# Three chunks of T[0] in one gather, and an earlier turn for the last batch's fourth product

**Trace summary.** The page is one execution under the profiler, slowest core; times in us unless marked ns, Lnnn a source line. Parts: engine busy times, 40 slices in busy tenths (PEclk is TensorE's granted clock), DMA queues, the critical chain, the costliest instruction groups (busy, mean ns, idle before and its releaser), DMA issues.

```text
span 58.7 us, 770 instructions; the slowest of 8 cores (56.3 to 58.7 us)
## 1 busy us (share of the span) xinstructions
PE 50.6 (86%) x246; PEld 39.1 (67%) x246; DVE 37.9 (65%) x73; ACT 27.4 (47%) x51; POOL 8.2 (14%) x14
## 2 busy tenths in 40 slices
PE   0999919929899999999999699999999993999910
PEld 0333307618588888888888388888877992999900
DVE  1030084027192693599906999999999999994720
ACT  2700362052550860770004999947999993004000
POOL 2027777773000000000000000000000000000000
PEclk9999999999999999999999999999999999999999
DMA  0277657999999999999999992069000004930893
GB/s 0 15 56 246 204 64 170 288 276 313 301 276 274 332 338 349 329 307 324 341 341 385 430 396 84 11 268 447 0 0 0 0 0 179 424 123 0 287 304 130
DMA packets 3428, 12.64 MB, mean 215 GB/s; under 512 B 480, under 2 KB 1504, under 8 KB 2528
## 3 DMA queue, kind: packets, MB, share of 16 engines
q1 hardware_dynamic: 2400, 8.26, 41.0%
q0 software_dynamic: 880, 4.19, 24.5%
q10 hardware_dynamic: 144, 0.13, 0.7%
HBM read 8.39 MB, written 4.19 MB: 214 GB/s over the span
## 4 chain that ended last, share of the span: by engine, by line
DMA 38%; ACT 16%; DVE 16%; PE 10%; POOL 9%; issue 4%
DMA t_in<-table,index 35%; POOL t_in L184 9%; ACT t_high L310 6%; ACT x_high L313 6%; DVE t_low L365 4%; DVE x_low L359 4%; PE y_sum L264 4%; DMA token<-tokens 4%; ACT x_in L306 3%; PE y_sum L268 3%; PE y_sum L266 3%; DVE sums L381 3%; DVE t_in L371 2%; DVE product L449 1%; ACT t_high L302 1%
## 5 line engine op out<-in xcount | busy, mean ns | idle before, releaser
L234 PE MATMUL y_sum<-x_high,t_high 128*128 128x512 f32 x44 | 12.0, 395 | 1.7 <-ACT t_high L285 1.2
L365 DVE TENSOR_TENSOR t_low<-t_in,t_high 128x512 fp32r<-128x512 f32 x12 | 8.3, 688 | 6.0 <-ACT t_high L285 4.5
L238 PE MATMUL y_sum<-x_high,t_low 128*128 128x512 f32 x44 | 11.8, 389 | 0.0
L242 PE MATMUL y_sum<-x_low,t_high 128*128 128x512 f32 x44 | 11.8, 389 | 0.0
L234 PEld LDWEIGHTS y_sum<-x_high,t_high 128*128 128x128 f32 x44 | 8.0, 188 | 4.4 <-issue 2.9
L359 DVE TENSOR_TENSOR x_low<-x_in,x_high 128x512 fp32r<-128x512 f32 x12 | 8.2, 691 | 3.9 <-ACT x_high L279 3.7
L302 ACT CAST t_high<-t_in 128x512 fp32r<-128x512 f32 x8 | 4.9, 618 | 10.3 <-DVE t_in L371 10.3
L238 PEld LDWEIGHTS y_sum<-x_high,t_low 128*128 128x128 f32 x44 | 8.3, 188 | 1.7
L242 PEld LDWEIGHTS y_sum<-x_low,t_high 128*128 128x128 f32 x44 | 8.3, 188 | 1.7
L279 ACT CAST x_high<-x_in 128x512 fp32r<-128x512 f32 x12 | 7.3, 617 | 4.4 <-DMA x_in<-x 4.4
L264 PE MATMUL y_sum<-x_high,t_low 128*128 128x256 f32 x28 | 8.1, 290 | 1.0 <-DVE product L449 0.9
(11 more groups left out here) (43 smaller groups left out, 41.8 us busy)
## 6 DMA issues: line engine op xcount, KB each, us to landing
out<-x_in SPq DMA_DIRECT2D x3, 1024.0 KB, 4.0
x_in<-x SPq DMA_DIRECT2D x4, 512.0 KB, 12.2
x_in<-x SPq DMA_DIRECT2D x2, 1024.0 KB, 17.9
out<-t_in SPq DMA_DIRECT2D x3, 256.0 KB, 2.3
out<-t_in SPq DMA_DIRECT2D x1, 128.0 KB, 2.3
out<-t_in ACTq DMA_DIRECT2D x1, 128.0 KB, 1.9
t_in<-table,index POOLq DMA_INDIRECT x7, 12.6
token<-tokens SPq DMA_DIRECT2D x1, 2.0 KB, 2.1
```

The costliest lines, as they stand in the source:

```text
L234: nc.tensor.matmul(tile(b, m), t_high[s][:, c, columns(m)], x_high[s][:, c], start=(c == 0), stop=False)
L238: nc.tensor.matmul(tile(b, m), t_low[s][:, c, columns(m)], x_high[s][:, c], start=False, stop=False)
L242: last = nc.tensor.matmul(tile(b, m), t_high[s][:, c, columns(m)], x_low[s][:, c], start=False, stop=(c == TILES - 1))
L365: nc.vector.tensor_tensor(t_low[s][:, c], t_in[b][:, c], t_high[s][:, c].bitcast(F32), ALU.subtract)._wait_ge(t_high_ready, b * TILES + c ...
```

**Timings so far.**

| What | Value |
|---|---|
| Median of 3 runs | 60.38 us (60.05 to 61.24) |
| The profiled execution's own time | 60.25 us |
| Its span in the trace (slowest core; all cores 56.3 to 58.7) | 58.7 us |
| Busy: TensorE, VectorE, ScalarE, GpSimd | 50.6, 37.9, 27.4, 8.2 us |
| TensorE waits: for the zeros, for t_high of batch 0 (L292, L285), for product_12 (L449), for x_high (L279) | 1.4, 1.3, 1.2, 0.9, 0.5 us |
| DMA moved from 8.8 us to 14.7 us (slices of 1.47 us) | 170, 288, 276, 313 GB/s |
| Granted TensorE clock | full in all slices |

**Task.**

```python
def reference(x, itok_B_1_98, L0_cond_T):     # x (32, 512, 512), T (100, 512, 512), float32
    Tb = T[itok_B_1_98 - 1]                   # one 512x512 matrix for each batch, by index
    return x + jnp.einsum('bij,bjk->bik', Tb, x)
```

**Modification.** Gather pieces of T[0]: chunk 0 alone as before, then chunks 1, 2 and 3 in one indirect DMA; there is one gather less, so the counts for which the loads of x[2] and x[3] wait fall by one. ScalarE copies `product_1` out of PSUM before the four results of batch 2 (`copy_y(2, m)`), not after them. VectorE makes `product_12` after the low parts of the first four products, not of the first five.

```diff
-PIECES = {0: (1, 1, 2), 1: (2, 2), 2: (4,), 3: (4,)}
+PIECES = {0: (1, 3), 1: (2, 2), 2: (4,), 3: (4,)}
...
-            sp.dma_start(x_in[2][:], x[2, :, :TILES])._wait_ge(gather_begun, 6).then_inc(x_loaded[2, 0], 16)
-            sp.dma_start(x_in[3][:], x[3, :, :TILES])._wait_ge(gather_begun, 7).then_inc(x_loaded[3, 0], 16)
+            sp.dma_start(x_in[2][:], x[2, :, :TILES])._wait_ge(gather_begun, 5).then_inc(x_loaded[2, 0], 16)
+            sp.dma_start(x_in[3][:], x[3, :, :TILES])._wait_ge(gather_begun, 6).then_inc(x_loaded[3, 0], 16)
...
             cast_t(0, 1, t_loaded[0][1])
             cast_x(0, 2, x_loaded[0, 2])
-            cast_t(0, 2, t_loaded[0][2])
+            cast_t(0, 2, None)
...
+            nc.scalar.copy(product_1[:], bank(0))._wait_ge(block_product_ready, 1).then_inc(product_1_ready, 1)
             for m in range(TILES):
                 copy_y(2, m)
-            nc.scalar.copy(product_1[:], bank(0))._wait_ge(block_product_ready, 1).then_inc(product_1_ready, 1)
...
-            for k, (left, right, _, _) in enumerate(PRODUCTS[:5]):
+            for k, (left, right, _, _) in enumerate(PRODUCTS[:4]):
                 cut_left(k, left)
                 cut_right(k, right)
             dve.wait_ge(block_product_ready, 2)
             nc.vector.tensor_tensor(product_12[:], bank(1), product_1[:], ALU.add)._wait_ge(
                 product_1_ready, 1).then_inc(product_12_ready, 1)
-            for k, (left, right, _, _) in enumerate(PRODUCTS[5:], 5):
+            for k, (left, right, _, _) in enumerate(PRODUCTS[4:], 4):
                 cut_left(k, left)
                 cut_right(k, right)
```

**Outcome.** Slower: a run takes 7.2% more time than it did.

The kernel became slower: 64.47 us median (64.29 to 64.73, 4 runs) against 60.25 us, a ratio of 1.072 (95% interval 1.068 to 1.077). The time lies outside the forecast range, and 4.2 us were added where 0.5 us had been forecast. In some executions, of the kernel before too, the cores of one die show a lower clock than the others and the time is longer; they are left out of the ratios, of the traces and of all times of the experiments.

A forecast was written before the change was run, and what follows sets the result against it. TensorE and VectorE were taken to bound the kernel in turn. About 0.7 us of late chunk 1 left after absorption, less 0.2 us gained in the tail, made it 0.5 us slower: 60.8 us, range 59.7 to 62.0 us.

The forecast's parts named there:

- The landing of the joined piece: Head, T[0]: the 768 KB gather lands as one, at 13.9 to 15.3 us, taken as 14.3 us.
- What the late start costs: Head: TensorE begins chunk 1 2.1 us later; waits and slack absorb part, about 0.7 us remain.
- waits that it had anyway: TensorE: 0.17 us at chunk 2, 0.5 us for x_high at batch 2, 0.7 us of slack in the tail absorb delay.
- the 0.7 us that the prediction had left over: Head: delay of chunk 1 remaining after the absorbed waits, about 0.7 us, before the tail's 0.2 us gain.
- The tail: Last products: the 0.91 us wait before product four goes, but VectorE loses no work; sixth product at 52.75 us, gaining 0.2 us.
- a slack of 0.7 us in the tail: Sixth product: TensorE would be there at 52.05 us, VectorE lets it start about 52.75 us; 0.7 us absorb delay.
- The other side: Head gathers: longer rows win bandwidth from x, land at 13 us, T[2] 0.8 us earlier; end 1 us earlier, 59.4 us.

**Why the prediction was wrong.**

The main cause of the 4.2 us is TensorE's clock, which fell to half in or just after the gap that the joined gather opened. Filling that gap with 16 matmuls on zeros, with the data just as late, brought the full change from 1.072 to 1.028 of the time before, and the gather change alone from 1.047 to 1.010: 2.2 to 2.7 us. The new order in the tail cost another 1.1 to 1.5 us: the gather change alone took 1.047 of the time before, and the tail change alone 0.999. The late data cost 0.6 us.

*The landing of the joined piece.* The prediction put it between 13.9 and 15.3 us, likeliest 14.3 us, from the bytes to be moved and the DMA rate. (1.3 MB at 290 GB/s from 9 us on end at 13.5 us, not 13.9 us.) This held in the mean: its first cast began at 14.75 us in the mean of the eight cores, but at 15.5 and 15.7 us on the latest two, the slowest core among them. Before, chunk 1 was cast at 11.7 us in the mean and chunks 2 and 3 from 15.4 us. The piece thus landed 0.65 us sooner than the old pair, but chunk 1 came 3 us later, as the program may use nothing of a DMA until all of it is down. The Trainium skill, page "DMA: Bandwidth & Descriptors", section "Why a DMA increments its semaphore by 16 and not by 1", says that only the full count means that all data landed; the cast here did wait for the whole of the 768 KB.

*What the late start costs.* The prediction let TensorE start chunk 1 2.1 us late, and took up 1.4 us of that in waits that it had anyway (at chunk 2, at batch 2, in the tail), at the full clock of before. With the gap filled and the old order in the tail, the kernel lost 0.6 us (ratio 1.010), close to the 0.7 us that the prediction had left over. That is luck in part, as both terms were too small: on the slowest core the start was 3.5 us late, and 2.8 us of it were taken up. From the start of chunk 1 to the first product went 30.02 us in place of 31.45 us, and from there to the last matmul 9.96 us in place of 11.28 us, 1.4 and 1.3 us taken up where the prediction had 0.7 us each. The first and the last matmul of the products in the kernel before:

```profile
44.41 0.35 PE L264 MATMUL y_sum<-x_high,t_low 128*128 128x256 f32 x1
...
55.69 0.28 PE L268 MATMUL y_sum<-x_high,t_high 128*128 128x256 f32 x1
```

*The step that failed* is the unstated one under this sum: that TensorE, once its data are there, works at the speed of before. The granted clock of the kernel before was read as full, and the prediction kept every matmul at that price, when the clock had held while the idle times were short: the longest wait of TensorE for T[0] once it had begun with batch 0 was 0.9 to 2.0 us on the eight cores. The change made them 3.4 to 5.0 us, and all eight cores show a mean clock of 0.94 to 0.97. On the slowest core the twelve matmuls of chunk 1 took 5.14 us, not 2.72 us. The rows for this were at hand: the forecast gap was 3.2 us (1.06 plus 2.1 us), longer than any that the trace had shown at full clock, and neither the sum nor the range nor the named risk held a term for it.

*The tail, a second step that failed.* The prediction said that the copy of product_1 ahead of batch 2's results removes a wait of 0.91 us ahead of the fourth product, that VectorE loses no work, and that the sixth product would then wait, so that only 0.2 us are gained. With the tail change alone the wait of 0.8 us did turn up ahead of the sixth product, and the ratio was 0.999 (0.993 to 1.004): right in kind, the 0.2 us too small to be seen. What it missed is that its two parts are not independent. It counted a slack of 0.7 us in the tail as room for a late TensorE, taking VectorE's times as fixed. A late TensorE couldn't use it: with the new order the seven products take 11.01 us on the slowest core with the gathers of before (10.65 to 11.14 us on the eight cores), and 11.02 us on every core when the data are late. It makes VectorE late too, since product_12 needs the second product: with the full change VectorE stood idle for 5.30 us ahead of it, with the two cuts of the fifth product already possible but placed behind it. With the old order and late data the products take 9.96 us, so the new order costs 1.06 us there. With the gap filled and the clock full it costs as much: 1.028 against 1.010 of the time before, 1.1 us.

*The other side.* The strongest way that the prediction named was that the joined rows win bandwidth and let T[2] land early. The piece did land sooner than the old pair, by 0.65 us and not at 13 us, but it couldn't help, as the chain no longer ran through T[2].

**What to carry to other kernels.**

Before joining DMAs, ask which chunk is needed first, and how long the engine stands still until the last byte of the joined one; where TensorE's new gap is longer than any that the trace shows at full clock, put a term for the half clock in the sum, as it can cost more than the wait itself (here 2.2 to 2.7 us against 0.6 us). A gap that can't be avoided may be filled with matmuls on zeros, as 16 of them, 3.63 us long, did here. In an in-order engine, put what waits for another engine behind all that is already possible: moving it forward gained nothing measurable here while the other engine was on time (0.999), and cost 1.06 us when it was late.

**What the runs showed of the hardware.**

The length of the gap alone doesn't decide. With the tail changed alone and the gathers of before, the slowest core had a gap of 1.9 us ahead of chunk 1, which began at 12.86 us, and its clock fell all the same, in the work behind the gap: to 0.64 in the mean from 13 to 15 us and 0.51 from 15 to 17 us (mean of the whole 0.966), while core 7 of the same execution kept a clock of 1.00 over a gap of 2.68 us ahead of chunk 2. The windows of that slowest core:

```profile
11.00:13.00 2.00, 0.14 (x1) 0.17 (x2) 0.25 (x1) 0.88 (x2) 1.55 (x4) 1.00 0.97 301
13.00:15.00 2.00, 2.00 (x7) 1.54 (x8) 1.14 (x2) 0.36 (x1) 0.59 (x1) 0.64 0.97 285
15.00:17.00 2.00, 2.00 (x6) 1.61 (x5) 0.93 (x2) 1.58 (x3) 0.00 (x0) 0.51 1.07 283
17.00:19.00 2.00, 2.00 (x10) 1.62 (x9) 0.97 (x2) 0.08 (x1) 0.00 (x0) 1.00 0.98 293
```

The kernel before is near this edge too: its trace shows a full clock on all cores, but in nine of the ten executions of it that were timed beside the experiments one or two cores have a mean clock of 0.964 to 0.971. The Trainium skill, page "TensorE: Matmul & The Clock Gate", part 1, says that the monitor runs freely and isn't reset when a kernel starts; two cores of one execution that answer differently to like gaps agree with that, but no run here shows where the monitor stood.

The low clock also lasted differently from core to core: cores 1 and 5 of the kernel after began chunk 1 at full clock (its first four matmuls 1.17 us) and fell only during it, with a mean clock of 0.97; the six cores at 0.945 or less began it at half clock (2.04 to 2.05 us for the first four). Why two fell later wasn't tested.
